# A pairwise-interaction tower: every round's halves added by a transfer in the first half of quarters 2 to 4

**Profiler page.** The page is one execution under the profiler, slowest core; times in us unless marked ns, Lnnn a source line. Parts: engine busy times, 40 slices in busy tenths (PEclk is TensorE's granted clock), DMA queues, the critical chain, the costliest instruction groups (busy, mean ns, idle before and its releaser), DMA issues.

```text
span 1279.4 us, 15067 instructions
## 1 busy us (share of the span) xinstructions
PE 1213.6 (95%) x6016; PEld 427.6 (33%) x6016; DVE 935.3 (73%) x840; ACT 84.5 (7%) x137; POOL 756.9 (59%) x767
## 2 busy tenths in 40 slices
PE   1379999999999999999999999999999999999999
PEld 0123333333333333333333333333333333333333
DVE  0248888989854688898864578988885568899970
ACT  0000000000100000000010000000011000000001
POOL 6777757577643567776763447777764355773310
PEclk9879999999999999999999999999999999999999
DMA  3244359998955789998995569999995477998840
GB/s 85 61 131 110 84 133 202 217 199 190 226 127 125 162 183 204 205 209 189 221 204 108 126 150 208 206 219 196 203 213 126 109 172 174 214 197 201 187 108 0
DMA packets 74684, 210.56 MB, mean 165 GB/s; under 512 B 20020, under 2 KB 20404, under 8 KB 60536
## 3 DMA queue, kind: packets, MB, share of 16 engines
q0 software_dynamic: 36176, 135.31, 54.7%
q1 hardware_dynamic: 38304, 74.15, 18.4%
q10 hardware_dynamic: 136, 0.14, 0.0%
HBM read 76.35 MB, written 0.01 MB: 60 GB/s over the span
## 4 chain that ended last, share of the span: by engine, by line
PE 85%; POOL 6%; DMA 4%; DVE 2%; issue 2%; DVEq 0%; ACT 0%; POOLq 0%
PE u L517 49%; PE z_ps L543 19%; PE x_ps L554 6%; POOL nat L358 6%; PE x_ps L496 3%; PE u L512 3%; DMA w_sb<-in_w_chunks 2%; DVE prod L473 2%; PE u L554 2%; PE x_ps L560 2%; DMA prod<-prod 1%; PE u L519 1%; PE u L611 1%; PE x_ps L566 0%; POOL prod L378 0%
## 5 line engine op out<-in xcount | busy, mean ns | idle before, releaser
L473 DVE TENSOR_TENSOR prod<-u,emb_t 128x1024 f32<-128x1024 f32 x720 | 835.2, 1218 | 227.9 <-PE u L519 225.3
L517 PE MATMUL u<-q_sb,w_sb 64*128 64x512 f32 x1520 | 735.1, 613 | 3.9 <-DMA w_sb<-in_w_chunks 2.9
L519 PE MATMUL u<-q_sb,w_sb 64*128 64x512 f32 x1520 | 735.5, 614 | 0.0
L358 POOL DMA_INDIRECT nat<-in_tbl,ids_sb x640 | 618.3, 966 | 197.1 <-issue 194.2
L517 PEld LDWEIGHTS u<-q_sb,w_sb 64*128 64x128 f32 x1520 | 262.1, 187 | 415.2 <-issue 248.5
L543 PE MATMUL z_ps<-prod,four 128*32 128x512 f32 x1952 | 272.3, 600 | 2.8 <-DVE prod L484 1.5
L519 PEld LDWEIGHTS u<-q_sb,w_sb 64*128 64x128 f32 x1520 | 262.1, 188 | 0.0
L374 POOL DMA_DIRECT2D prod<-prod x109 | 105.8, 971 | 252.4 <-DVE prod L473 233.8
L543 PEld LDWEIGHTS z_ps<-prod,four 128*32 128x32 f32 x1952 | 52.5, 108 | 171.7 <-issue 97.6
L496 PE MATMUL x_ps<-ident,nat 128*128 128x128 f32 x320 | 55.3, 298 | 56.8 <-DMA nat<-in_tbl,ids_sb 56.8
L394 ACT ACTIVATE q_sb<-x_ps 128x512 f32<-128x512 f32 x80 | 47.8, 598 | 648.6 <-PE x_ps L496 623.5
(11 more groups left out here) (24 smaller groups left out, 136.9 us busy)
## 6 DMA issues: line engine op xcount, KB each, us to landing
prod<-prod POOLq DMA_DIRECT2D x109, 1024.0 KB, 8.4
w_sb<-in_w_chunks SPq DMA_DIRECT2D x160, 320.0 KB
emb_t<-q_sb SPq DMA_DIRECT2D x288, 64.0 KB
nat<-in_tbl,ids_sb POOLq DMA_INDIRECT x640
w_sb<-in_w SPq DMA_DIRECT2D x1, 1792.0 KB, 7.9
w_sb<-in_w SPq DMA_DIRECT2D x1, 512.0 KB, 8.4
ids_sb<-in_ids SPq DMA_DIRECT2D x1, 240.0 KB, 4.4
z_t<-in_dense_t ACTq DMA_DIRECT2D x4, 32.0 KB, 2.0
```

The costliest lines, as they stand in the source:

```text
L358: nc.gpsimd.indirect_dma_start(out=nat[:, g % NAT_SLOTS, b, f, :], out_offset=None, in_=tables[2 * p + f], in_offset=bass.IndirectOffsetOn ...
L473: nc.vector.tensor_tensor(prod[:, slot, :, :], u[:, j % U_SLOTS, :, :], emb_t[:, g, half:half + 1, :].to_broadcast([P, 2, QB]), ALU.mult). ...
L517: nc.tensor.matmul(u[:, j % U_SLOTS, 0, :], w[0:E, :], q_sb[0:E, q_slot(t, p), :], start=True, stop=True)
L519: nc.tensor.matmul(u[:, j % U_SLOTS, 1, :], w[E:P, :], q_sb[E:P, q_slot(t, p), :], start=True, stop=True).then_inc(u_ready, 1)
```

**Timings so far.**

- median of 3 runs: 1281.28 us (1280.82 to 1281.7)
- the profiled execution: 1281.14 us, its span 1279.4 us
- TensorE (PE) busy: 1213.6 us, 95%
- VectorE (DVE) busy: 935.3 us, 73%
- GpSimd (POOL) busy: 756.9 us, 59%
- software DMA queue (transfers that add, gathers): 135.31 MB, 54.7% of 16 engines' span
- hardware DMA queue q1 (matrices, copies): 74.15 MB, 18.4%
- transfers that add (`prod<-prod`): 109, of 1024 KB each, median 8.4 us from issue to landing

**Reference program.**

```python
e = jnp.stack([tbl_0[ids[:, 0]], ..., tbl_39[ids[:, 39]]], axis=1)
p = e[:, rowidx]
q = e[:, colidx]
z = jnp.einsum('bie,fie,bif->bi', p, param, q)
h = jnp.concatenate([z, dense_ctx], axis=1)
h = jnp.maximum(h @ W_top1 + b_top1, 0.0)
h = jnp.maximum(h @ W_top2 + b_top2, 0.0)
y = h @ W_top3
```

**Modification.**

`added_by` names who adds the halves of the round that ends with job `n` of quarter `t`. `START[7]` is job 98 of 200. In quarters 2 to 4 (`t` is 1 to 3) every round that ends before it is now added by a transfer; before, every third of them (`i % 3 == 2`) was left to TensorE. The condition on `n` in the line for "pool" is left out, since the rounds that it kept from GpSimd are now decided two lines above.

```diff
     i = [m for m in range(len(ROUNDS)) if ROUNDS[m][1] == 4].index(r)
     if t == 0 and n < START[6] or t == QUARTERS - 1 and n >= JOBS - 10:
         return None
+    if t > 0 and n < START[7]:
+        return "dma"
     if i % 3 == 2:
-        return "pool" if t == QUARTERS - 1 and n > START[7] else None
+        return "pool" if t == QUARTERS - 1 else None
     return "dma"
```

**Estimate beforehand.** TensorE was taken to bound the kernel, DMA engines close behind. Each of three quarters loses 4 us to waits and keeps 2.6 us of gain, ending 1.4 us later, 4 us in all: 1285 us, range 1268 to 1297.

**Effect.** Slower: a run takes 1.3% more time than it did.

| | before | after |
|---|---|---|
| median | 1281.49 us (4 runs beside those of after) | 1299.52 us (1297.42 to 1300.52, 4 runs) |
| ratio | | 1.0134, 95% interval 1.0122 to 1.0146 |
| span of the profiled execution | 1279.4 us | 1295.6 us |
| TensorE busy | 1213.6 us | 1208.1 us |
| software DMA queue | 135.31 MB, 54.7% | 157.34 MB, 61.8% |

The kernel became 1.3% slower. TensorE has less work and the span is longer, so the time went into waits and into a slower clock. Of the clock's fall, a part lies at the start, where TensorE waits for the gathers: in the first 100 us it is at half for 23.9 us before and 41.0 us after. That costs nothing here, since the layers of quarter 1 begin at 359.94 and 359.19 us. What counts are the stretches behind it.

A forecast was written before the change was run, and what follows sets the result against it.

The forecast's parts named there:

- the direction: Whole kernel: slower by over 0.2%, chance 0.46; the forecast was 1285 us.
- the three chances: Whole kernel: 0.37 for faster by over 0.2%, 0.17 for within 0.2%, 0.46 for slower by over 0.2%.
- the price of the waits: Last four added rounds a quarter: 4 us become TensorE waits for transfers and also eat the 3.5 us saved there.
- the gain of a round: In 21 rounds of quarters 2 to 4, summing once takes 0.99 us instead of 1.86: 0.87 us each, 18.3 in all.
- where the gain is lost: Each quarter: the first three rounds keep their 2.6 us; the last four ask for 21 us where 11 are free.
- the waits of TensorE: Last four added rounds a quarter: about 10 us of transfers left over, 6 hidden, the other 4 become waits for transfers.
- the lag of the sums: Rounds are summed 13 jobs, about 17 us, after their last product; this hides some 6 us of transfer backlog.
- +1.4 each: Quarters 2 to 4: each ends 4 - 2.6 = 1.4 us later, three quarters 4 us.
- The other side: Quarters 2 to 4: lag and queue gaps hide the whole backlog, 18.3 us come off, 1263 us; faster had chance 0.37.

**Why the prediction had the direction right and the size wrong.**

The forecast was 1285 us, slower by 4, with a range of 1268 to 1297; 1299.52 us was measured, slower by 18. The direction had the largest of the three chances, 0.46. The step that failed is the price of the waits: the sum had no term for TensorE's clock, which cost about 10 us, and it looked for the waits at the wrong place, the sums instead of the matrices.

**The main cause.** In jobs 50 to 97 of quarters 2 to 4 the DMA engines were busy 0.84 to 0.88 before the change. The four transfers of 1 MB that it adds there in each quarter exceed what was free: 11 us in these 80. The 21 new transfers raised the time of the software queue from 54.7% of 1279.4 us to 61.8% of 1295.6 us, 4.8 us each, so four ask for 19 (the prediction had 5.2 and 21). The share went to 0.96 to 1.01 at 209 to 231 GB/s, TensorE's waits after the start-up grew from 6.7 to 31.1 us, and with four of them its clock fell to half for 3.4 or 6.8 us. With these 12 transfers alone the kernel took 1306.86 us, and with the nine in the rounds that end before job 50 alone 1273.58 us; with all 21, but half the bytes in the 12, it took 1274.97 us. In that last run the share was as high, 0.98 to 1.02, so the loss is what does not fit, not the high share itself.

**Right: the gain of a round.** A round summed once instead of twice was put at 0.87 us. With the nine rounds before job 50 alone 7.8 us were due, and 1282.4 us of the kernel before, timed beside it, fell to 1273.58. From one quarter's first layer to the next, the kernel before took 301.4 and 301.3 us (these begin at 359.94, 661.30 and 962.55 us); with those nine rounds alone it took 298.4 and 298.3 us, 2.9 less each time where 2.6 were due.

**Right: where the gain is lost.** The prediction separated three rounds a quarter, with room on the DMA engines, from four without. The two groups run by themselves bear it out, and they nearly add up: against 1282.4 us, timed beside both, they make -8.8 and +24.5, together +15.7, and the whole change made +18.0.

**Near in sum, wrong in kind: the waits of TensorE.** The prediction took 10 us of transfers left over a quarter, hid 6 of them in the lag of the sums (a round is summed 13 jobs after its last product), and let the other 4 and the 3.5 us saved there become waits of the sums for transfers: 7.5 us a quarter, 22.5 in all. The waits grew by 24.4 us. But only 7.7 of these were for transfers, and 16.7 were for the matrices. The lag of the sums hides nothing for the matrices, which share the DMA engines and had no time to spare: the trace before already showed TensorE waiting for them 2.9 us, three times up to 1.1 us, and this row was not used. In quarter 2 the kernel after waited 6.8 us for matrices and 3.4 for transfers, about 9 more than before. So the near total is in part luck. One figure of it is also off: 13 jobs at 33 products in 40 us are 15.8 us, not 17, which would have hidden 4.4 us instead of 6 and given about 1290 us by the same sum.

The Trainium skill, "DMA: Bandwidth & Descriptors", section "Issuing engines are not separate DMA queues", says that DMAs started by different engines run on the same 16 DMA engines and interleave. This trace agrees: a load that SyncE issued landed after 12.08 us instead of 9.91 where only GpSimd's transfers had been added.

**Left out, and the larger error: the clock.** No term of the sum had it. After waits of 2.4 to 5.0 us TensorE ran at 1.2 GHz for 3.4 or 6.8 us, four times. These are the four stretches (length, then busy time of PE, PEld, DVE, ACT and POOL, granted clock, DMA share, GB/s):

```profile
476.98:483.81 6.83, 5.33 (x14) 2.25 (x16) 2.45 (x2) 0.00 (x0) 1.37 (x2) 0.50 0.98 240
784.18:791.01 6.83, 4.79 (x12) 2.20 (x14) 2.11 (x2) 0.00 (x0) 0.97 (x1) 0.50 0.94 232
828.55:835.38 6.83, 5.76 (x20) 2.21 (x14) 2.21 (x2) 0.60 (x1) 1.92 (x2) 0.50 1.06 255
1094.79:1098.20 3.41, 3.41 (x9) 1.38 (x10) 1.23 (x1) 0.00 (x0) 0.00 (x0) 0.50 1.00 230
```

They make 23.9 us, and TensorE was busy for 19.3 of them; the rest lay in the waits themselves. Work that took 19.3 us at half clock takes half of that at full clock, so the clock cost about 9.6 us. This is an estimate from these rows.

**The sum as it was.** -18.3 us of sums, +24.4 us of waits beside the start-up (31.1 - 6.7), and about +9.6 us of clock make +15.7; the profiled span grew by 16.2 us. By quarters, from one first layer to the next: +6.3 and +8.0 us, and +2.6 us from the last of them to the end, where +1.4 each were forecast.

**A theory that fell on the way.** From the trace after, the matrix loads with their lead of 10 jobs looked like the cause, since 19.6 us were spent waiting for them. With a fourth slot for the matrices, a lead of 15 jobs, those waits are gone, and the sums wait 20.8 us for the transfers instead of 9.0. The change then still costs 15.7 us (1294.12 against 1278.41 us) beside the kernel before with the same slot. The row with the longest wait named what came last, not what was short: the DMA engines' time. This is what the prediction had assumed, and with four slots the waits are also of the kind that it named.

**The other side.** That the lag of the sums hides everything and 18.3 us come off (1263 us) was named as the strongest way to the other side. With the sums left out and no transfers in their place, which costs the DMA engines nothing, the kernel took 1270.67 us (1267.89 to 1274.36). Even then the waits for matrices grew, from 2.9 to 5.4 us, and the clock was at half once for 3.4 us. So the 18.3 us did not come off in full even without a transfer.

What stays open: the clock was not changed by itself in any run. Its share of about 10 us is worked out from the rows, not isolated. Why some waits of 2 to 3 us were followed by half clock and others were not is open too.

**What to carry to other kernels.**

When work moves from the bounding engine to DMA, go through the stretch where it lands: the free share times its length against the time that the transfers ask for. Where it does not fit, look for every transfer that shares the engines, the one that is already waited for first. Each wait of the bounding engine then has a second price, if it is TensorE: here, after waits of 2.0 to 5.0 us, though not after each of them, its next 3.4 or 6.8 us ran at half clock. And before a wait is cured by an earlier load, ask whether what it waits for is late or whether the engines that carry it are full: here the waits only changed their name.

**What the runs showed of the hardware.**

TensorE had been busy without a gap before it waited 4.94 us for a load. In that wait its granted clock fell to 0.50, and it stayed there for 6.8 us; matmuls that start every 0.43 us then started every 0.86. With the sums left out and no transfers, one wait of 2.0 us was followed by 3.4 us at half clock. Two waits of 2.63 and 2.43 us in the kernel after were not, nor were the single waits of up to 1.5 us in the kernel before, after its start-up.

Accumulating transfers from SBUF to SBUF together with the matrix loads and the gathers filled the 16 DMA engines (share 1.01 of two stretches of 40 us) at 229 and 231 GB/s. A transfer of 1 MB took 4.8 us of their time, by the software queue's share before and after. Half the bytes in 12 transfers, 6 MB of 232, decided over 24.5 us of 1299.5.
